# Head stages of an eight-layer stack: TensorE's order within a head, and a running sum moved into accumulating transfers

**Trace summary.** The page is one execution under the profiler, slowest core; times in us unless marked ns, Lnnn a source line. Parts: engine busy times, 40 slices in busy tenths (PEclk is TensorE's granted clock), DMA queues, the critical chain, the costliest instruction groups (busy, mean ns, idle before and its releaser), DMA issues.

```text
span 1405.0 us, 15957 instructions
## 1 busy us (share of the span) xinstructions
PE 1248.2 (89%) x5437; PEld 903.7 (64%) x5437; DVE 1015.3 (72%) x1204; ACT 760.2 (54%) x1654; POOL 537.8 (38%) x316
## 2 busy tenths in 40 slices
PE   8898579999999999888966899999999889999867
PEld 4455256676767666356743778777776578888635
DVE  3769598989898996317955999999996543333447
ACT  3452466767677776363335656665664344333257
POOL 1205463544445450107713544334340255655300
PEclk9999678999999999989987999999999899999979
DMA  2000211121212110105203222122210233434100
GB/s 100 4 5 0 97 68 45 54 71 53 72 53 71 53 42 1 44 6 135 79 1 112 83 83 85 56 86 90 90 38 1 91 107 112 122 106 108 42 0 31
DMA packets 36006, 87.72 MB, mean 62 GB/s; under 512 B 6384, under 2 KB 12160, under 8 KB 35555
## 3 DMA queue, kind: packets, MB, share of 16 engines
q1 hardware_dynamic: 35939, 86.86, 19.7%
HBM read 85.33 MB, written 1.50 MB: 62 GB/s over the span
## 4 chain that ended last, share of the span: by engine, by line
PE 74%; DVE 11%; ACT 7%; issue 5%; DMA 1%; POOL 1%; SPq 0%; DVEq 0%; ACTq 0%; POOLq 0%
PE bank L1655 12%; PE bank L1672 7%; PE bank L848 6%; PE bank L1194 5%; PE bank L788 4%; PE bank L1261 4%; PE bank L858 4%; PE bank L828 4%; PE bank L133 3%; PE bank L1207 3%; PE bank L838 2%; PE bank L820 2%; PE bank L460 2%; PE bank L1249 2%; PE bank L1221 2%
## 5 line engine op out<-in xcount | busy, mean ns | idle before, releaser
L584 POOL TENSOR_TENSOR arena<-arena 128x1024 f32<-128x1024 f32 x64 | 185.4, 2898 | 253.3 <-DVE arena L591 241.0
L591 DVE TENSOR_TENSOR_SCAN arena<-arena 128x1024 f32<-128x1024 f32 x64 | 158.7, 2480 | 2.7 <-ACT arena L574 2.7
L598 DVE TENSOR_TENSOR arena<-arena 128x1024 f32<-128x1024 f32 x64 | 119.2, 1862 | 0.1
L1853 POOL TENSOR_TENSOR arena<-arena 128x512 f32<-128x512 f32 x68 | 95.0, 1402 | 63.0 <-DVE arena L1800 51.7
L1785 DVE TENSOR_TENSOR hidden_low<-arena,hidden_high 128x512 fp32r<-128x512 f32 x68 | 55.6, 853 | 77.2 <-ACT hidden_high L1722 76.8
L902 ACT ACTIVATE arena<-bank,arena 128x256 f32<-128x256 f32 x128 | 70.2, 569 | 73.3 <-DVE arena L985 73.3
L1655 PE MATMUL bank<-h_high,w_high 128*128 128x512 f32 x272 | 108.5, 399 | 1.4 <-ACT arena L512 0.8
L1655 PE MATMUL bank<-h_low,w_high 128*128 128x512 f32 x272 | 107.6, 396 | 0.0
L1655 PE MATMUL bank<-h_high,w_low 128*128 128x512 f32 x272 | 107.3, 394 | 0.0
L1800 DVE TENSOR_TENSOR arena<-arena,bank 128x512 f32<-128x512 f32 x68 | 46.1, 685 | 74.7 <-PE bank L1655 55.2
L1821 POOL TENSOR_TENSOR w_low<-arena,w_high 128x512 fp32r<-128x512 f32 x34 | 51.2, 1505 | 124.0 <-ACT w_high L1702 123.5
(11 more groups left out here) (285 smaller groups left out, 3423.2 us busy)
## 6 DMA issues: line engine op xcount, KB each, us to landing
arena<-s_bc_dram SPq DMA_DIRECT2D x32, 1024.0 KB, 5.4
arena<-in_l2e_w_dram SPq DMA_DIRECT2D x25, 256.0 KB, 3.6
arena<-in_l_w_dram SPq DMA_DIRECT2D x16, 384.0 KB, 3.1
arena<-l2e_share_dram SPq DMA_DIRECT2D x20, 256.0 KB, 4.0
arena<-l1e_share_dram SPq DMA_DIRECT2D x18, 256.0 KB, 4.0
arena<-in_l_qk_dram SPq DMA_DIRECT2D x16, 256.0 KB, 5.8
arena<-in_l2e_w_dram SPq DMA_DIRECT2D x25, 128.0 KB, 3.3
arena<-in_l1e_w_dram SPq DMA_DIRECT2D x9, 256.0 KB, 3.8
```

The source lines that it names most:

```text
L584: pool.tensor_tensor(self.fed[e][:, :], self.du[:, e, :], self.bc[n % 2][:, 0, :], ALU.mult).then_inc(self.fed_ready, 1)
L591: dve.tensor_tensor_scan(self.state[e][:, :], self.decay[e][:, :, :].rearrange("p b l -> p (b l)"), self.fed[e][:, :], 0.0, ALU.mult, ALU. ...
L598: eng.tensor_tensor(self.state[e][:, :], self.state[e][:, :], self.bc[n % 2][:, 1, :], ALU.mult).then_inc(self.weighed_ready, 1)
L1853: pool.tensor_tensor(self.hidden[:, t, :], self.gated[:, t, :], self.row_share[s][:, half(t)], ALU.mult).then_inc(self.hidden_ready, 1)
```

**Timings so far.**

| | before |
|---|---|
| time, median of 3 | 1414.4 us (1410.69 to 1414.86) |
| the profiled execution | 1406.83 us, span 1405.0 us |
| PE busy | 1248.2 us (89%) |
| DVE busy | 1015.3 us (72%) |
| ACT busy | 760.2 us (54%) |
| POOL busy | 537.8 us (38%) |
| chain that ended last | PE 74%, DVE 11%, ACT 7%, issue 5% |

**Task.**

```python
# second attention: 16 heads of 128
q = rmsnorm((hidden_states @ Wq).reshape(B, Sq, H, D), gq)
k = rmsnorm((encoder_hidden_states @ Wk).reshape(B, Skv, H, D), gk)
v = (encoder_hidden_states @ Wv).reshape(B, Skv, H, D)
attn = softmax(einsum('bqhd,bkhd->bhqk', q, k) * scale)
out = einsum('bhqk,bkhd->bqhd', attn, v).reshape(B, Sq, H * D) @ Wo

# the scan: 256 channels x 16 states, for all 256 steps
def step(state, inp):
    d, b, c, u = inp
    dA = exp(d[..., None] * A)
    state = state * dA + (d * u)[..., None] * b[:, None, :]
    y = einsum('bdn,bn->bd', state, c)
    return (state, y)
y = y + D[None, :, None] * x
y = y * silu(z)
```

**Patch.** In both head stages the addition of the weighed state to y moves from a VectorE instruction to a DMA from SBUF to SBUF with an adding destination, issued by GpSimd; the next scan of that chunk, and the next addition, wait for it. In the first head stage alone, the key norms are placed between the two halves of the transposes, the query norms are halved and placed between the mixes, and ScalarE's divisions and copies are put in an order to match. VectorE's second copy of turned probabilities moves ahead of its second weighing.

```diff
     def scan_step(self, dve, n, e):
         if n:
-            dve.wait_ge(self.y_added, 2 * n + 1 + e + self.past["y_added"])
+            dve.wait_ge(*self.added(e, n))
...
-    def sum_step(self, dve, n, e):
-        dve.wait_ge(self.weighed_ready, 2 * n + e + 1 + self.past["weighed_ready"])
-        dve.wait_ge(self.y_added, 2 * n + e + 1 + self.past["y_added"])
-        dve.tensor_tensor(self.y[:, e, :], self.y[:, e, :], self.state[e][:, :], ALU.add).then_inc(self.y_added, 1)
+    def added(self, e, n):
+        return (self.y0_added, self.y1_added)[e], 16 * n + self.past[("y0_added", "y1_added")[e]]
+
+    def sum_step(self, pool, n, e):
+        pool.wait_ge(self.weighed_ready, 2 * n + e + 1 + self.past["weighed_ready"])
+        if n:
+            pool.wait_ge(*self.added(e, n))
+        else:
+            pool.wait_ge(self.y_begun, e + 1 + self.past["y_begun"])
+        pool.dma_start(self.y[:, e, :], self.state[e][:, :], accum_op=ALU.add).then_inc(
+            (self.y0_added, self.y1_added)[e], 16)
...
@@ KeyNormedHeads.tensor, per head j
                 queries(j)
-                key_norms(j)
-            if j:
-                turn(j - 1)
-            if j < self.HEADS:
-                query_norms(j)
-            if j:
-                mixes(j - 1)
+            for t in range(NH):
+                if j:
+                    turn(j - 1, (2 * t, 2 * t + 1))
+                if j < self.HEADS:
+                    key_norm(j, t)
+            for t in range(NH):
+                if j < self.HEADS:
+                    query_norms(j, t)
+                if j:
+                    mixes(j - 1, t)
             if j < self.HEADS:
                 scores(j)
...
@@ KeyNormedHeads.scalar, per head j
             if j:
                 exps(j - 1)
+                divide(j - 1, 0)
             if j < self.HEADS:
                 copy_keys(j)
...
+                divide(j - 1, 1)
             for n in range(NH):
                 if j < self.HEADS:
                     copy_queries(j, n)
                 if j:
-                    divide(j - 1, n)
-            if j:
-                divide(j - 1, 2)
-                divide(j - 1, 3)
-                for b in (1, 3):
-                    act.wait_ge(*self.at("turned", 4 * (j - 1) + b + 1))
-                    act.activation(self.probs_t[:, b, :], c.bank[2 + b][:, :],
-                                   ACT.Copy).then_inc(self.sems["turned_copied"], 1)
+                    divide(j - 1, 2 + n)
+            for n in range(NH):
+                if j:
+                    copy_turned(j - 1, 2 * n + 1)
+                if j < self.HEADS:
+                    key_logs(j, n)
...
@@ KeyNormedHeads.vector
                 guest.weigh_step(dve, j, 0)
-                guest.sum_step(dve, j, 0)
                 guest.scan_step(dve, j, 1)
             if j:
                 copy_turned(j - 1, 0)
+                copy_turned(j - 1, 2)
             if j < guest.STATES:
                 guest.weigh_step(dve, j, 1)
-            if j:
-                copy_turned(j - 1, 2)
-            if j < guest.STATES:
-                guest.sum_step(dve, j, 1)
...
@@ KeyNormedHeads.gpsimd
                                    ALU.mult).then_inc(self.sems["q_squared"], 1)
+            guest.sum_step(pool, j, 0)
             if j + 1 < guest.STATES:
                 guest.feed_step(pool, j + 1, 1)
             if j + 1 < self.HEADS:
                 split(j + 1)
+            guest.sum_step(pool, j, 1)
...
```

More of the change, by code:

```diff
@@ L421, in __init__ @@
          self.small_ready, self.series_begun, self.series, self.a_ready, self.zeroed, self.bc0_loaded, self.bc1_loaded,
-         self.decay_ready, self.fed_ready, self.scan_ready, self.weighed_ready, self.y_added), self.past = c.signals(
+         self.decay_ready, self.fed_ready, self.scan_ready, self.weighed_ready, self.y_begun, self.y0_added,
+         self.y1_added), self.past = c.signals(
             "scan", loaded=80, taps_ready=1, in_ready=4, conv_copied=4, u_ready=2, dbl_ready=2,
@@ L426, in __init__ @@
             zeroed=2, bc0_loaded=4 * n, bc1_loaded=4 * n, decay_ready=n, fed_ready=n, scan_ready=n,
-            weighed_ready=n, y_added=n + 2)
+            weighed_ready=n, y_begun=2, y0_added=8 * n, y1_added=8 * n)
     def sync_load(self, sp):
@@ L554, in vector_begin @@
             dve.tensor_scalar(self.y[:, e, :], self.u[:, e, :], self.cols[:, e, 6:7], None,
-                              ALU.mult).then_inc(self.y_added, 1)
+                              ALU.mult).then_inc(self.y_begun, 1)
             dve.memset(self.decay[e][:, :, 0:1], 0.0).then_inc(self.zeroed, 1)
@@ L599, in weigh_step @@
                           ALU.mult).then_inc(self.weighed_ready, 1)
-    def sum_step(self, dve, n, e):
-        dve.wait_ge(self.weighed_ready, 2 * n + e + 1 + self.past["weighed_ready"])
-        dve.wait_ge(self.y_added, 2 * n + e + 1 + self.past["y_added"])
-        dve.tensor_tensor(self.y[:, e, :], self.y[:, e, :], self.state[e][:, :], ALU.add).then_inc(self.y_added, 1)
+    def added(self, e, n):
[8 more added lines that the diff above has]
+            (self.y0_added, self.y1_added)[e], 16)
     def end_sums(self, dve):
-        dve.wait_ge(self.y_added, 2 * self.STATES + 2 + self.past["y_added"])
+        for e in range(self.EC):
+            dve.wait_ge(*self.added(e, self.STATES))
 class ScanLayer:
@@ L806, in fold, with key_norm, query_norms @@
                       start=True, stop=True).then_inc(self.sems["fold_ready"], 1)
-        def key_norms(j):
-            pe.wait_ge(*self.at("p0_free", 4 * j + 2))
-            pe.matmul(c.bank[0][:, :], c.ones_hd[:, :], self.k_sq[:, half(0)], start=True,
+        def key_norm(j, t):
+            pe.wait_ge(*self.at(("p0_free", "p1_free")[t], (4, 3)[t] * j + 2))
+            pe.matmul(c.bank[t][:, :], c.ones_hd[:, :], self.k_sq[:, half(t)], start=True,
                       stop=True).then_inc(self.sems["proj_ready"], 1)
[L812 to L819, removed]
+        def query_norms(j, t):
+            if t == 0:
+                pe.wait_ge(*self.at("p0_free", 4 * j + 3))
+            pe.wait_ge(*self.at("q_squared", 2 * j + t + 1))
+            tiles = self.TILES // NH
+            for n in range(t * tiles, (t + 1) * tiles):
                 mm = pe.matmul(c.bank[0][:, n:n + 1], self.q_sq[:, n * P:(n + 1) * P], c.ones_hd[:, 0:1],
                                start=True, stop=True)
-            mm.then_inc(self.sems["proj_ready"], 1)
+            if t == NH - 1:
+                mm.then_inc(self.sems["proj_ready"], 1)
         def scores(j):
@@ L831, in scores, with turn @@
                 mm.then_inc(self.sems["scores_ready"], 1)
-        def turn(h):
-            for b in range(BATCH):
+        def turn(h, batches):
+            for b in batches:
                 pe.wait_ge(*self.at("probs_ready", 8 * h + 2 * b + 2))
@@ L840, in turn, with mixes @@
                 mm.then_inc(self.sems["turned"], 1)
-        def mixes(h):
+        def mixes(h, t):
             pe.wait_ge(*self.at("turned_copied", 4 * h + 4))
[L844 to L850, removed]
+            bank = take("mix", 2 * h + t)
+            for b in (2 * t, 2 * t + 1):
+                for k in range(2):
+                    mm = pe.matmul(bank[:, (b % 2) * SEQ:(b % 2 + 1) * SEQ], self.ctx_tok[:, 2 * b + k, :],
+                                   self.probs_t[:, b, k * SEQ:(k + 1) * SEQ], start=k == 0, stop=k == 1)
+            mm.then_inc(self.sems["mixed"], 1)
         def out(pair, t):
@@ L921, in copy_queries, with key_logs, copy_turned @@
             act.activation(self.q[:, half(t)], c.bank[t][:, :], ACT.Copy).then_inc(self.sems[("p0_free", "p1_free")[t]], 1)
+        def key_logs(j, t):
+            act.wait_ge(*self.at("proj_ready", 7 * j + 5 + t))
+            act.activation(self.rms_k[:, half(t)], c.bank[t][:, :], ACT.Ln,
+                           bias=c.eps5[:, 0:1]).then_inc(self.sems[("p0_free", "p1_free")[t]], 1)
+        def copy_turned(h, b):
+            act.wait_ge(*self.at("turned", 4 * h + b + 1))
+            act.activation(self.probs_t[:, b, :], c.bank[2 + b][:, :], ACT.Copy).then_inc(self.sems["turned_copied"], 1)
         def key_roots(j):
[L924 to L927, removed]
             for t in range(NH):
```

**Effect.** Change in run time: -3.5%.

| | before | after |
|---|---|---|
| time, median of 4 | 1412.86 us (1410.69 to 1414.86) | 1364.48 us (1360.38 to 1365.47) |
| ratio to before, 95% interval | | 0.9652 (0.9626 to 0.9679) |
| the profiled execution's span | 1405.0 us | 1363.6 us |
| PE busy | 1248.2 us | 1214.7 us |
| DVE busy | 1015.3 us | 919.8 us |

The 1414.4 us given ahead for the kernel before is the median of the first three of these four runs. Stages are measured from the start of one instruction to the start of the other.

The account below looks back on a forecast made before the run. TensorE was taken as busy 34.22 of 35 us at full clock in the second head stage, 32.62 at clock 0.90 in the first. Sum: 1414.4 - 28 = 1386 us, range 1366 to 1412.

Parts of the forecast that it names:

- the size of the recovered share: First head stage: a little over half of 53 us of slow mixes and idle time comes back, 28 us.
- 30 us of slow mixes: First head stage: 224 mixes at 519 ns against 387 for scores of the same shape, 30 us at stake.
- 23 us of idle time: First head stage: TensorE idles 22.9 us in all ahead of the one-column query norms, 23 us at stake.
- The account of the order: First head stage: splitting the thin stretch, key norms between transposes and query norms between mixes, wins the expected 28 us.
- The sums: First head stage: 65.7 us of sums leaving VectorE let the new order run; alone they gain little.
- The second stage: Second head stage: removing 73.1 us of VectorE sums, in TensorE's shadow, is worth nearly nothing.
- The transfers' cost: Both head stages: 64 accumulates of 512 KB land in 4 to 7 us, some 8 us available, no wait expected.
- The feared slow transfer: Accumulates land in 12 us or more, second-stage scans wait about 2 us per head, 1440 us; chance of slower 0.17.

**Why the prediction was wrong.**

The forecast was 1386 us, within 1366 to 1412; the kernel took 1364.48 us against 1412.86, a gain of 48.4 us where 28 had been forecast. The direction and the place were right, the size was not.

**The main cause.** Before the change TensorE stood idle for 1.26 us in nearly every head of the first head stage, between the transposes and the query norms, because the query norms write a bank that ScalarE had not yet read, and ScalarE copied the last transposes first. After that gap and the one-column norms the granted clock fell to 0.50 for 3.4 us, which covers most of the mixes: a mix lasted 519 ns on average, 389 after the change. Two runs show that the gap is the cause. With the key norms back ahead of the transposes and ScalarE's old order, the gap returns, the clock is 0.93 from 245 to 490 us, and the kernel takes 1405.5 us, though the query norms stay halved between the mixes. With the same TensorE order but ScalarE's logarithms ahead of its copies, the gap is gone, the clock stays at 1.00 from 245 us on, and the kernel takes 1363.65 us.

The place of the gap counts, and not only its length. With the new order and the sums kept on VectorE, TensorE was idle for about 1.55 us in each of twelve heads, ahead of the scores and behind full-width mixes, 17.7 of 245 us in all against 13.3 before the change, and the clock stayed at 1.00. The Trainium skill ("TensorE: Matmul & The Clock Gate", "What's actually happening") says that "the default state is throttled, and activity releases the throttle". The windows agree in so far as the half clock comes behind the one stretch of a head that joins an idle gap to one-column products; the idle time alone does not foretell it here.

**The step that failed: the size of the recovered share.** The forecast named two terms, 30 us of slow mixes (224 of them at 132 ns more each) and 23 us of idle time, 53 in all, and took "a little over half" of the sum, 28 us, on the ground that some waits would stay: that for the four turned copies, and ScalarE's divisions between its copies. They do not stay. TensorE waits 0.7 us ahead of the mixes in the whole stage, and the idle time ahead of the query norms fell from 22.9 to 4.9 us, of which 4.8 is one wait of the first head. The first term was too large as well, since matmuls overlap and the difference of their durations counts more than TensorE loses: the busy time of the 256 mixes fell from 85.8 to 62.9 us. So 22.9 us and 18.0 us came back, 40.9 in all, and the first stage became 44.8 us shorter between the two profiled runs. The two terms are also not independent, which is why a share was the wrong form: close the gap and both come back, leave it and the clock's part stays lost.

**The account of the order: mostly wrong.** Splitting the thin stretch was taken as the remedy, with key norms between the transposes and query norms between the mixes. Neither split is needed. With the query norms whole ahead of both mixes the kernel takes 1363.4 us, and with all transposes in one run behind the key norms, but ScalarE's logarithms ahead of its copies, 1363.65 us. What pays is that ScalarE frees the bank in time. No run undoes both splits at once with the gap closed.

**The sums: half right.** That the transfers alone bring little is so: 1414.99 us, ratio 1.0015 (0.9994 to 1.0036). That they are what lets the new order run is not so: with the order alone, and the sums on VectorE, the clock is 1.00 from 245 us on and the kernel takes 1383.81 us, about 29 us less than before. But they are worth 19 us on top of it, which the forecast had not priced. With the sums on VectorE that engine is busy for 34.4 to 34.5 of 35 us, and TensorE waits 23.4 us in the first stage for the scaled keys, which stand behind a sum; before the change that wait was 2.8 us, and with the transfers it is 3.3. The order uncovers this limit and the transfers remove it. That the order alone gives nearly the 28 us of the forecast is chance: the wait that held it there is not one of those the forecast had named.

**The second stage: right.** It was said to gain nearly nothing, since TensorE was busy for 34.22 of 35 us there. With its sums back on VectorE the kernel takes 1361.99 us, no more than the changed one.

**The transfers' cost: right in size, not quite in effect.** They were put at 4 to 7 us to landing and land in 5.8 to 6.1. No scan was to wait for one; nearly all find theirs done, but six of the second stage wait, 10.7 us in all. TensorE shows nothing of it that can be told from scatter: its second stage took 329.7 to 334.2 us in the traces with transfers there, and 331.7 to 332.0 without. The feared slow transfer, 12 us and 1440 us for the kernel, did not come. The Trainium skill ("DMA: Bandwidth & Descriptors", "Anatomy of one DMA — SWDGE (gpsimd) path") fits a transfer issued by GpSimd as 2.0 us and the bytes over 436 GB/s; by that 512 KB would be an estimated 3.2 us. The accumulates here take nearly twice that, and the measurement decides.

**What to carry to other kernels.**

When the same product is slower in one place than in another, look at the granted clock there and then at the idle time ahead of the fall, and at the work on both sides of it. A gap of 1.26 us between transposes and one-column products cost more here in clock (22.9 us of slower mixes) than in itself (19.0 us of waits), while a gap of 1.55 us among full-width products cost no clock at all. The cure was ScalarE's two logarithms moved ahead of two copies; that this would do alone, in the kernel before with nothing else changed, no run shows. Price such a gap whole: its own length and the slow work behind it come back together. And price slow matmuls by their busy time, not by their durations, which overlap. An engine that waits for the bottleneck gains nothing from less work, but once a better order shortens the bottleneck, the same relief can pay (here 19 us on top of 29); so judge two such changes together as well as apart.

**What had not been expected of the hardware.**

Taking the 64 sums (138.8 us) off VectorE lowered its busy time by only 95.5 us. Of the missing 43.3 us, 37.9 are in the weighing, an instruction with two operands in SBUF, whose 64 instances grew from 119.2 to 157.1 us, or from 1862 to 2455 ns each. The timeline of the changed kernel shows the place, VectorE first and GpSimd below it:

```profile
309.96 3.92 DVE L599 TENSOR_TENSOR arena<-arena 128x1024 f32<-128x1024 f32 x1
```

```profile
309.52 0.87 POOL L613 DMA_DIRECT2D y<-arena  x1
310.13 2.65 POOL L585 TENSOR_TENSOR arena<-arena 128x1024 f32<-128x1024 f32 x1
```

The feed ends at 312.78 us and the weighing 1.10 us later, at 313.88, which is little less than its shortest whole duration of 1.20 us: it seems to have waited for the feed and then run. It is a pattern: in the changed kernel's trace 28 of the 64 weighings end 1.08 to 1.09 us behind a GpSimd product (1.10 above is from rounded figures), and the six that meet none take 1.20 to 1.22 us. Before the change the sums took a part of such meetings: 47 of the 64 overlap a GpSimd product and take 2.51 us on average, the other 17 take 1.22. The Trainium skill ("SBUF — State Buffer", "SBUF: two separate sides") describes this as "an exclusive lock, not a bandwidth split" between a VectorE instruction with two SBUF inputs and GpSimd. The rows agree with it, but no run here took the feed away to test it.
